# Reordering the first input's key products, the causal mask's addition and the first head's weighting in an attention and expert kernel

## The edit

In the first input the two key products begin with the passes that use the high half of the layer norm's output, ahead of the value products; the pass with its low half comes behind them. The first head's projection runs pass by pass instead of slice by slice, and waits for each slice's half as it comes to it. ScalarE and VectorE's orders around it move by one split. The causal mask is added by the first head of the first input, so the first selection leaves its four additions out. For the three later inputs, ScalarE instead of VectorE multiplies the first head's logits by their weight.

```diff
--- before.py
+++ after.py
@@ -588,8 +588,8 @@
             ln_affine_first()
             split_hi(1)
             split_hi(2)
+            split_hi(3)
             kv_hi(0, (0,))
-            split_hi(3)
             split_hi(4)
             kv_hi(0, (1, 2))
 
@@ -604,6 +604,12 @@
                 src = QLB[t] if at(gi, *range(H)) else LG[t % 2]
                 act.activation(rl[:, t % 2, 0:(t + 1) * P], src[:, 0:(t + 1) * P], ACT.Relu,
                                scale=1.0 / (SQ * SQ)).then_inc(s["relu_ok"], 1)
+                if at(gi, *range(H, H * B, H)):
+                    act.wait_ge(s["relu_ok"], n + 1)
+                    act.wait_ge(s["iw_ok"], gi // H + 1)
+                    act.wait_ge(s["mask_ok"], gi // H)
+                    act.activation(idx[:, span(t)], rl[:, t % 2, 0:(t + 1) * P], ACT.Identity,
+                                   scale=iw[:, t, 0:1]).then_inc(s["acc_ok"], 1)
 
             def qi_first(h):
                 act.wait_ge(s["qi_mm"], h + 1)
@@ -822,12 +828,11 @@
             def topk(b, midway):
 
                 dve.wait_ge(s["acc_ok"], 4 * H * (b + 1))
-                if b == 0:
-                    dve.wait_ge(s["causal_ok"], 1)
-                for t in range(TT):
-                    diag = idx[:, OFF[t] + t * P:OFF[t] + (t + 1) * P]
-                    ins = dve.tensor_tensor(diag, diag, causal[:], ALU.add)
-                link(ins)
+                if b > 0:
+                    for t in range(TT):
+                        diag = idx[:, OFF[t] + t * P:OFF[t] + (t + 1) * P]
+                        ins = dve.tensor_tensor(diag, diag, causal[:], ALU.add)
+                    link(ins)
                 for r in range(TOPK // 8):
                     if r in midway:
                         midway[r]()
@@ -881,7 +886,11 @@
                 if first:
                     if t == 0:
                         dve.wait_ge(s["iw_ok"], bi + 1)
-                    ins = dve.tensor_scalar(idx[:, span(t)], r, iw[:, t, 0:1], None, ALU.mult)
+                        dve.wait_ge(s["causal_ok"], 1)
+                    else:
+                        dve.tensor_scalar(idx[:, OFF[t]:OFF[t] + t * P], r[:, 0:t * P], iw[:, t, 0:1], None, ALU.mult)
+                    ins = dve.scalar_tensor_tensor(out=idx[:, OFF[t] + t * P:OFF[t] + (t + 1) * P], in0=r[:, t * P:(t + 1) * P],
+                                                   scalar=iw[:, t, 0:1], in1=causal[:], op0=ALU.mult, op1=ALU.add)
                 else:
                     dve.wait_ge(s["acc_ok"], n - 3)
                     ins = dve.scalar_tensor_tensor(out=idx[:, span(t)], in0=r, scalar=iw[:, t, bass.ds(h, 1)],
@@ -1009,13 +1018,15 @@
                     if at(h, 0, 1):
                         if bs > 0 or not at(h, 0):
                             q_lo(h)
-                        acc(h, bi, 0, at(h, 0))
+                        if h == 1:
+                            acc(h, bi, 0, False)
                     else:
                         acc(h, bi, 0, False)
                         beside(h)
                         q_lo(h)
-                    for t in range(1, TT):
-                        acc(h, bi, t, at(h, 0))
+                    if not at(h, 0):
+                        for t in range(1, TT):
+                            acc(h, bi, t, False)
                     softmax(h)
 
                 def last_q(h, u):
@@ -1173,6 +1184,45 @@
                     three(bank[:], [((lambda a, i=i, k=k: small(i, a, k)), (lambda c, k=k: hh[:, c, k, :]))
                                     for k in range(KT)]).then_inc(s["kv_mm"], 1)
 
+            def kv_first():
+                hh = hT[0]
+
+                def by_keys(i, bank, x, c, k, **flags):
+                    return pe.matmul(bank[:], small(i, c, k), hh[:, x, k, :], **flags)
+
+                pe.wait_ge(s["ln_aff"], 2)
+                pe.wait_ge(s["w_hi"], 1)
+                for c in (HI, LO):
+                    if c == LO:
+                        pe.wait_ge(s["w_lo"], 1)
+                    for k in range(KT):
+                        if c == HI:
+                            pe.wait_ge(s["ln_hi"], k + 1)
+                        for i, bank in enumerate((KIB, KB)):
+                            by_keys(i, bank, HI, c, k, start=(c == HI and k == 0), stop=False)
+                pe.wait_ge(s["ln_affv"], 2)
+                pe.wait_ge(s["ln_lo"], KT)
+                for i, bank, n in ((2, VB, HD), (3, IB, H)):
+                    for t in range(TT):
+                        ins = three(bank[:, t * n:(t + 1) * n],
+                                    [((lambda a, t=t, k=k: hh[:, a, k, tok(t)]), (lambda c, i=i, k=k: small(i, c, k)))
+                                     for k in range(KT)])
+                    ins.then_inc(s["kv_mm"], 1)
+                for i, bank in enumerate((KIB, KB)):
+                    for k in range(KT):
+                        ins = by_keys(i, bank, LO, HI, k, start=False, stop=(k == KT - 1))
+                    ins.then_inc(s["kv_mm"], 1)
+
+            def project_first():
+                bank = QB[0][0]
+                for w, x in ((HI, HI), (HI, LO), (LO, HI)):
+                    for k in range(KT):
+                        if x == HI:
+                            pe.wait_ge(s["w_hi" if w == HI else "w_lo"], k + 2)
+                        ins = pe.matmul(bank[:], wqi[:, w, k, 0:HD], hT[0][:, x, k, :],
+                                        start=(w == HI and x == HI and k == 0), stop=(w == LO and k == KT - 1))
+                return ins
+
             def project(bank, w, h, hh):
                 return three(bank[:], [((lambda a, k=k: w[:, a, k, bass.ds(h * HD, HD)]), (lambda c, k=k: hh[:, c, k, :]))
                                        for k in range(KT)])
@@ -1187,9 +1237,10 @@
 
             def qi_first(h):
                 if h == 0:
-                    pe.wait_ge(s["w_lo"], 5)
                     pe.wait_ge(s["kv_lo"], 1)
-                elif h == 1:
+                    project_first().then_inc(s["qi_mm"], 1)
+                    return
+                if h == 1:
                     pe.wait_ge(s["iw_ok"], 1)
                 project(QB[h % 2][0], wqi, h, hT[0]).then_inc(s["qi_mm"], 1)
 
@@ -1209,7 +1260,7 @@
             ln_first(range(2))
             modulation_columns(True)
             ln_first(range(2, TT))
-            kv(0)
+            kv_first()
             qi_first(0)
             for h in range(H):
                 if h < H - 1:
```

## The computation

```python
h = layernorm(x) * (1 + ca) + sa
qi = hadamard(h @ wq_idx)          # 16 heads of 128
ki = hadamard(h @ wk_idx)
iw = h @ w_iw
logits = relu(einsum('bthd,bsd->bhts', qi, ki))
I = einsum('bth,bhts->bts', iw, logits)
I = where(causal, I, -1e30)
vals, idx = top_k(I, 64)
# attention of q = h @ wq over the chosen rows of k = h @ wk and v = h @ wv,
# then @ wo, the residual, a second layernorm, and 16 routed experts beside a shared one
```

## Baseline

| what | value |
|---|---|
| time before, median of 3 runs | 1826.45 us (1822.83 to 2636.15) |
| the profiled execution's own time | 1824.8 us |
| its span | 1822.8 us, 40059 instructions |
| TensorE (PE) busy | 1769.0 us, 97% of the span |
| VectorE (DVE) busy | 1381.7 us, 76% |
| ScalarE (ACT) busy | 992.6 us, 54% |
| DMA, mean | 182 GB/s |

### Its profile

One profiled execution on the slowest core, in us unless ns is written; L12 is line 12 of the kernel. 1 busy time (PEld: TensorE's weight loads), 2 busy tenths in 40 slices (PEclk: granted clock), 3 DMA queues, 4 the chain that ended last, 5 costly groups with the idle time before them and its releaser, 6 DMA issues. The chain is left out here.

```text
span 1822.8 us, 40059 instructions
## 1 busy us (share of the span) xinstructions
PE 1769.0 (97%) x13200; PEld 1086.1 (60%) x13200; DVE 1381.7 (76%) x2986; ACT 992.6 (54%) x2010; POOL 370.0 (20%) x612
## 2 busy tenths in 40 slices
PE   7998999999999999999999999999999999999998
PEld 3444555555555555546645444878888887884443
DVE  5888887968778787788857555777777777777996
ACT  5535766246661566618844334666666666663332
POOL 0000000000000000001100771332323232224750
PEclk9999999999999999999999999999999999999999
DMA  9941433133331333316628885788888888867983
GB/s 365 398 155 36 109 60 60 44 88 67 58 65 43 85 63 68 79 65 116 113 79 195 300 290 189 261 297 301 287 294 288 299 287 290 305 213 261 303 277 117
DMA packets 277259, 331.34 MB, mean 182 GB/s; under 512 B 194216, under 2 KB 195752, under 8 KB 270000
## 3 DMA queue, kind: packets, MB, share of 16 engines
q1 hardware_dynamic: 253104, 189.66, 36.8%
q0 software_dynamic: 24064, 140.52, 21.5%
HBM read 216.87 MB, written 67.13 MB: 156 GB/s over the span
## 5 line engine op out<-in xcount | busy, mean ns | idle before, releaser
L475 POOL TENSOR_SCALAR erec<-erec 128x1 f32<-128x1 f32 x256 | 49.2, 192 | 854.3 <-DVE erec L961 853.0
L1917 DVE SCALAR_TENSOR_TENSOR wp<-raw,wp 128x2816 f16<-128x2816 f32 (+1 forms) x90 | 199.7, 2219 | 20.7 <-ACT wp L1719 20.7
L662 ACT ACTIVATE probs<-probs,nmx 128x512 f32<-128x512 f32 (+3 forms) x256 | 141.0, 552 | 81.1 <-DVE nmx L977 81.0
L2186 PE MATMUL fb<-tiles,wp 128*128 128x256 f16 (+1 forms) x1728 | 169.5, 255 | 0.0
L1719 ACT ACTIVATE wp<-raw 128x2816 f16<-128x2816 f32 (+1 forms) x90 | 165.5, 1839 | 3.9 <-DMA raw<-in_w13s 3.8
L2202 PE MATMUL fb<-wp,rhp 128*128 128x512 f16 (+3 forms) x864 | 163.9, 343 | 0.0
L2186 PEld LDWEIGHTS fb<-tiles,wp 128*128 128x128 f16 x1728 | 144.7, 98 | 16.1
L1922 DVE SCALAR_TENSOR_TENSOR wp<-raw,wp 128x1536 f16<-128x1536 f32 (+1 forms) x92 | 114.6, 1245 | 48.6 <-ACT wp L1724 48.5
L1778 ACT ACTIVATE rhp<-rhf 128x256 f16<-128x256 f32 (+1 forms) x144 | 54.8, 381 | 174.7 <-DVE rhf L1993 174.7
L887 DVE SCALAR_TENSOR_TENSOR small<-rl,iw,small 128x128 f32<-128x128 f32 x240 | 124.7, 546 | 15.6 <-ACT rl L605 15.6
L1082 PE MATMUL pair<-kiT,qiT 128*128 128x128 f16 (+3 forms) x624 | 107.9, 298 | 15.1 <-ACT rl L605 4.5
(11 more groups left out here) (327 smaller groups left out, 3586.1 us busy)
## 6 DMA issues: line engine op xcount, KB each, us to landing
raw<-in_w13s SPq DMA_DIRECT2D x42, 512.0 KB, 5.4
sorted_scratch<-zrow SPq DMA_DIRECT2D x20, 1024.0 KB, 13.4
tiles<-sorted_scratch SPq DMA_DIRECT2D x32, 512.0 KB, 6.7
expert_scratch<-later SPq DMA_DIRECT2D x32, 512.0 KB, 3.6
raw<-in_w2s SPq DMA_DIRECT2D x44, 256.0 KB, 3.2
xt<-in_x SPq DMA_DIRECT2D x20, 256.0 KB, 5.5
oT<-in_wqi SPq DMA_DIRECT2D x4, 1024.0 KB, 7.8
wo<-in_wmod SPq DMA_DIRECT2D x4, 1024.0 KB, 11.7
```

Of the source, the lines that this page charges most:

```text
L662: act.activation(probs[:, span(t)], probs[:, span(t)], ACT.Exp, scale=-1.0, bias=nmx[:, t:t + 1], accum_out=esum[:, t:t + 1]).then_inc(s[" ...
L1917: dve.scalar_tensor_tensor(out=wp13[:, slot, LO, 0:width], in0=raw13[:, slot, 0:width], scalar=SW, in1=wp13[:, slot, HI, 0:width], op0=ALU ...
L2186: ins = pe.matmul(HB[u][ct][0:m, g, 0:w], wp13[:, u, a, a0:a0 + m], xT[:, u, c * KT + k, 0:w], start=(n == 0), stop=(n == 11))
```

## On the chip

New time over old: 0.9984, so close to no change.

Over 20 runs each, the changed kernel took 1822.27 us at the median (1820.66 to 1824.17) and the kernel before 1825.16 us. The ratio is 0.9984, 95% interval 0.9978 to 0.9991: 2.9 us shorter, the interval being 1.6 to 4.0 us (the ratios times 1825.16). One run of before at 2636.15 us is left out of the comparison.

The account below looks back on a forecast made before the run. TensorE was taken to end last at the start and in the first input's heads, with VectorE's chain binding the changed start. Terms -3.7 - 0.9 + 2.5 gave about -2 us: 1824.0 us, range 1819 to 1828.

Parts of the forecast that it names:

- The start: First input's start: early key passes and the pass-wise first projection leave VectorE's chain binding; 3 to 4.4 us gained, 3.7 summed.
- near 33: End in us of VectorE's fourth weight split at the start, its third split no longer waiting 0.98 us for ScalarE.
- The first selection: First input's first selection: four mask additions leave VectorE's chain, 0.9 us gained; added operations in first head fall into idle time.
- Head 0 of the second input: ScalarE waits for the mask before its second relu, blocking TensorE's queue, about 8.5 us in all; gives back about 2.5 us.
- its way to a slower end: TensorE, idle longer before the mask, restarts at lower clock; blocked queue costs 7 us, ScalarE late at later inputs: 1829 us.
- The two later inputs: First heads of the two later inputs: the mask is long done, so plus or minus 0.5 us each.
- The sum: Whole kernel: -3.7 - 0.9 + 2.5 = about -2 us, for 1824.0 us expected.

## Review

### Why the prediction was right, and which of its terms were not

- **Main cause.** The kernel is 2.9 us shorter because the first input's start is shorter: sixteen of its 24 key passes now run in a hole of TensorE at 17 to 23 us, and the first projection no longer waits as a whole for VectorE's last split of the weights. In the first trace the first head's logits begin 4.55 us sooner: 2.2 us because that split ends at 32.49 us instead of 34.67, and 2.4 us because TensorE has 2.88 us of work left behind it instead of 5.25. With the start's reorder alone the kernel took 1821.18 us, 4.1 us less than before (ratio 0.9978, 0.9969 to 0.9987). With the early passes made to wait for the low halves, and all else as changed, it took 1826.28 us, 1.0 us more than before and 4.0 us more than the changed kernel. So the gain needs the hole filled. Whether filling it would do alone was not run. Two estimates from the rows say that it takes both: before's projection behind a filled hole could gain no more than the 2.2 us by which the split ends sooner, and the new projection behind before's order of the products no more than the 0.63 us for which TensorE waited for that split.
- **The start, said to be 3 to 4.4 us and 3.7 in the sum.** In the five traces of kernels with the hole filled, the first logits came 3.46 to 4.55 us sooner than in the trace before (36.46 to 35.37 against 39.92), 3.9 us in the mean. The size and the mechanism held: VectorE's last split at the end of the chain, one short pass and the second projection behind it. One step of the working did not. Taking the 0.98 us that VectorE waited for ScalarE off the split's end at 34.67 us gives 33.7, not the "near 33" that was written; by its own terms the sum came to about 3.4 us, so part of the agreement is luck. What was missing is a second wait in the same chain: VectorE stood 1.08 us until ScalarE had copied the value products out, and this wait is gone in two traces and 0.54 or 0.55 us in three. It shrank because the value products ended sooner: they took 5.95 us before, at a granted clock of 0.50 at first, and 4.03 or 4.04 us in all five traces. The prediction named the clock only as a danger at the second input, not as a gain here. The Trainium skill, "TensorE: Matmul & The Clock Gate", section "Part 1: The HAM clock gate", says that the array's throttled clock is the default and activity releases it. The trace before agrees: the clock was 0.65 over TensorE's idle time from 19 to 22.9 us, 0.50 over the first products behind it, and 1.00 from 28.9 us on. The Trainium skill says in the same section that the number of slow matmuls differs between runs. Here the same sixteen passes took 3.80 us in two traces and 5.39 or 5.40 us in three.
- **The first selection, said to be 0.9 us.** From the first logits to the end of the mask it is 109.98 or 110.00 us in the three traces with the mask's addition in its old place and 109.15 to 109.21 us in the five with the new one: 0.8 us. The term held at that mark, and the added operations in the first head cost nothing to see. At the end the gain is not seen: the start and the mask's place together, without ScalarE's weighting, took 1822.31 us, and the start alone 1821.18 us, with intervals that overlap.
- **Head 0 of the second input, said to give back 2.5 us.** The mechanism was right: ScalarE waits for the mask ahead of its second relu, TensorE waited 8.71 us for that relu, and scores and two projections queued behind it. Both of its sizes were off. Head 1's first logits came 10.4 us behind the mask's end (6.0 us before), not 8.5, since the scores ran at the lower clock (0.51): 4.4 us given back there. This is the restart at a lower clock that the prediction named as its way to a slower end, at 7 us. But 3.3 us returned in the same head, since its logits and scores, which ran at the lower clock before (7.13 us), now ran at the full one (3.79 us). One microsecond was left, and the prediction had no term for this return.
- **The two later inputs, said to be within 0.5 us each.** They cost 0.7 us together, over 645 us between kernels with ScalarE's and with VectorE's weighting, with no overlap in eight traces. That is 0.35 us each if they share it equally.
- **The sum, said to be about -2 us, for 1824.0.** The marks of the first trace give -4.55 at the start, -0.8 in the first selection, +1.0 at the second input, +0.7 at the later ones, -0.45 over the fourth input's attention and the router, +1.1 in the experts: -2.9 us of span, as the medians say, and 1822.27 us lies in the range of 1819 to 1828. The last two are not shown to be effects of the change: the experts alone took 844.3 and 845.8 us in two traces of one kernel. That the sum came within a microsecond is in part luck, as its errors have opposite signs: the start (0.85 us more gain than its 3.7 in this trace) and the second input's head 0 (1.5 us less loss than its 2.5) against the later inputs (0.7 us) and what lies behind 804 us (0.65 us), both taken as nothing. And of the 1.7 us between 1824.0 and 1822.27, 1.3 us are the kernel before, whose median was 1826.45 us over 3 runs and 1825.16 us over 20.
- **Of the three parts, one is shown to gain.** That is the start. ScalarE's weighting alone made the kernel 2.1 us longer (1.0017, 1.0008 to 1.0026). Undoing it in the changed kernel nevertheless moved nothing measurable: 1821.86 against 1822.13 us on one chip. In the two pairs of traces the kernel without it was 1.3 and 2.7 us ahead up to 804 us, and lost 2.8 and 4.9 us in the fourth input's attention and the router. There TensorE waited 2.5 and 3.0 us longer for VectorE's attention output, and ScalarE 3.3 and 3.7 us for transposes by DMA where it was 0.6 us. The second of these traces is of a run 2.7 us above its kernel's median. What makes ScalarE wait longer is not settled.

### What to carry to other kernels

Look for passes that need only the operand that is ready first, and put them into the hole ahead of the one that is ready last; here the products behind the hole then ran at the full clock, a second gain. Let what follows wait for no more than it needs, or the gain stops at the next wait. Before moving work to an idle engine, read what stands behind it in that engine's program: here one wait for the mask, put ahead of a relu, closed TensorE's queue for 8.7 us. And price a stall to the next place where both kernels run alike, since the lower clock behind a stall is paid by whatever comes next.

### What the runs showed of the hardware

The granted clock falls at a time that differs between executions of one kernel, even where its instructions are the same up to there. In the second trace of the changed kernel it fell in the middle of the early key passes, although TensorE had idled as briefly as in the first (timeline, then windows):

```profile
19.22 5.40 PE L1191 MATMUL pair<-early,wsm 128*128 128x512 f16 x16 [1.88 <-ACT early L565]
24.45 4.03 PE L1093 MATMUL PJ<-wsm,early 128*128 128x128 f16 x96
```

```profile
19.00:22.00 3.00, 2.78 (x9) 0.91 (x10) 3.00 (x4) 3.00 (x5) 0.00 (x0) 0.72 0.99 391
22.00:24.50 2.50, 2.50 (x9) 0.94 (x8) 2.50 (x3) 2.50 (x3) 0.00 (x0) 0.66 0.90 331
```

The passes took 3.80 us in two of the five traces of kernels with the hole filled and 5.39 or 5.40 us in three. That is 1.6 us on one row between two executions of one kernel, of which 0.7 us reach the first logits (36.06 us against 35.37). A difference of this size in a single pair of traces is not a difference of the kernels.
